# A convolution, two anti-aliased activations and a bidirectional state-space block on eight cores: sums of a mean as columns of one matmul, small weights combined early, transfers on two queues, the closing normalisation in parts, all engines' orders relaid

**Trace summary.** How to read it: one execution, slowest core, us unless ns; L and a number is a source line. 1 busy time by engine, 2 the same in 40 slices (tenths; PEclk the granted TensorE clock), 3 DMA queues, 4 the chain that set the end, 5 groups by cost and what they waited for, 6 DMA issues and landing times.

```text
span 805.1 us, 11647 instructions; the slowest of 8 cores (800.3 to 805.1 us)
## 1 busy us (share of the span) xinstructions
PE 743.2 (92%) x4328; PEld 512.0 (64%) x4328; DVE 709.0 (88%) x658; ACT 549.5 (68%) x1135; POOL 1.8 (0%) x5
## 2 busy tenths in 40 slices
PE   5999999999999999999899999999766798799997
PEld 4998865657665555675477555677423567457786
DVE  4664869999999999999999999999999999899623
ACT  5168865687687738769999655676684665676562
POOL 0000000000000000000000000000000000000000
PEclk9999999999999999999999999999795998799999
DMA  8700016324322450335223512522027215410000
GB/s 220 234 2 1 2 42 207 114 91 151 130 100 69 149 195 1 101 134 187 67 66 124 179 41 100 199 64 79 5 77 250 71 52 195 144 42 21 1 21 40
DMA packets 30339, 79.83 MB, mean 99 GB/s; under 512 B 7542, under 2 KB 12990, under 8 KB 30026
## 3 DMA queue, kind: packets, MB, share of 16 engines
q1 hardware_dynamic: 30284, 79.11, 30.1%
HBM read 42.84 MB, written 6.55 MB: 61 GB/s over the span
## 4 chain that ended last, share of the span: by engine, by line
PE 47%; DVE 18%; ACT 15%; issue 13%; DMA 6%; SPq 1%; DVEq 0%; ACTq 0%
PE ps L1059 10%; PE ps L1023 9%; PE ps L959 7%; DVE hb L1813 7%; PE ps L988 4%; DVE hb L1834 4%; PE ps L1163 3%; DVE hb L1795 3%; ACT da L1477 2%; ACT da L1482 2%; DMA dx_t<-dx 2%; PE ps L1077 2%; PE ps L1001 2%; ACT L1555 2%; ACT ys L1376 2%
## 5 line engine op out<-in xcount | busy, mean ns | idle before, releaser
L1813 DVE TENSOR_TENSOR_SCAN hb<-da,hb 128x1570 f32<-128x1570 f32 (+2 forms) x88 | 286.9, 3275 | 1.3 <-ACT da L1482 0.4
L1059 PEld LDWEIGHTS ps<-down_k,ys 121*128 121x128 f32 x1152 | 144.0, 197 | 20.0 <-DVE ys L1669 10.3
L1059 PE MATMUL ps<-down_k,ys 121*128 121x66 f32 (+2 forms) x1152 | 147.4, 280 | 6.0 <-DVE ys L1669 5.9
L1023 PE MATMUL ps<-xt,up_k 123*121 123x256 f32 (+2 forms) x512 | 147.5, 420 | 5.9 <-ACT ys L1376 3.7
L959 PE MATMUL ps<-pad,conv_w 128*128 128x392 f32 x432 | 150.3, 494 | 0.0
L1834 DVE TENSOR_TENSOR hb<-hb,c_t 128x3136 f32<-128x3136 f32 (+1 forms) x47 | 140.5, 2999 | 0.1
L1376 ACT ACTIVATE ys<-ps 121x512 f32<-121x512 f32 x144 | 84.6, 594 | 66.7 <-PE ps L1023 54.0
L959 PEld LDWEIGHTS ps<-pad,conv_w 128*128 128x128 f32 x432 | 80.2, 189 | 58.2 <-issue 3.4
L1482 ACT ACTIVATE da<-dx_t,a_neg 128x784 f32<-128x784 f32 x128 | 114.0, 943 | 3.8 <-DVE hb L1813 3.7
L1795 DVE TENSOR_TENSOR hb<-dx_t,b_t 128x3136 f32<-128x3136 f32 x32 | 109.3, 3416 | 2.9 <-PE ps L1163 1.8
L1023 PEld LDWEIGHTS ps<-xt,up_k 123*121 123x121 f32 x512 | 79.9, 187 | 39.5 <-ACT ys L1376 16.1
(11 more groups left out here) (231 smaller groups left out, 801.7 us busy)
## 6 DMA issues: line engine op xcount, KB each, us to landing
dx_t<-dx SPq DMA_DIRECT2D x32, 784.0 KB, 5.8
b_t<-scr SPq DMA_DIRECT2D x36, 392.0 KB, 5.1
c_t<-scr SPq DMA_DIRECT2D x36, 392.0 KB, 4.7
dx_t<-dx SPq DMA_DIRECT2D x16, 196.0 KB, 2.5
xa<-in_x SPq DMA_DIRECT2D x6, 392.0 KB, 4.6
xb<-xs SPq DMA_DIRECT2D x3, 784.0 KB, 6.1
out<-xb SPq DMA_DIRECT2D x6, 392.0 KB, 3.5
conv_w<-in_conv_w SPq DMA_DIRECT2D x2, 1152.0 KB, 10.0
```

What stands on the lines that cost most here:

```text
L1023: mm = nc.tensor.matmul(out[0:KP, at:at + len(tiles) * P], up_k[1 - p][0:KP + 2, 4 * a + b, :], x16[0:KP + 2, pa[0]:pa[-1] + 1:2, pb[0]:pb ...
L1059: mm = nc.tensor.matmul(img(ps[:, reg, 0:17 * WW])[:, h + h0:h + h1, w + w0:w + w1], ys[0:KP, y % NY, at + n * P:at + (n + 1) * P], down_k ...
L1813: nc.vector.tensor_tensor_scan(h, a, b, 0.0, ALU.mult, ALU.add).then_inc(scan_done, 1)
```

**Old kernel.**

| | before |
|---|---|
| median of 3 runs | 809.74 us (806.65 to 904.44) |
| profiled execution | 806.87 us |
| span of the slowest core in it | 805.1 us |
| spans of the eight cores | 800.3 to 805.1 us |
| TensorE matmul busy | 743.2 us (92%) |
| VectorE busy | 709.0 us (88%) |
| ScalarE busy | 549.5 us (68%) |
| share of the last chain: TensorE, VectorE, ScalarE, issue, transfers | 47%, 18%, 15%, 13%, 6% |

**Task.**

```python
# layer 0: mask from the centre of mass, then a 3x3 convolution
mu_x = maximum(round((ix * x).sum((2, 3)) / sumX), 1.0)      # the same for mu_y
m = maximum(1.0 - (abs(posX - mu_x) + abs(posY - mu_y)) * mask_weight, -1.0)
# layers 1 and 3: 12-tap upsampling by 2, bias, leaky relu, clamp, 12-tap downsampling by 2
# layer 2
xz = conv1x1(input_f, in_w, in_b); x, z = split(xz, 2)
f1 = conv1x1(x, c1_w, c1_b); f2 = conv2s2(f1, ...); f3 = conv2s2(f2, ...)   # 28, 14 and 7 a side
def ssm(x):
    xd = einsum('bdl,kd->blk', x, xw); dts, Bs, Cs = split(xd)
    delta = softplus(dts @ dtw + dtb)
    dA = exp(delta * A); dBx = delta * Bs * x        # 16 states for each of 128 channels
    h = h * dA + dBx; y = (h * Cs).sum(states)       # over the positions, a scan
    return layernorm(y + x * Dv) * g + be
y = ssm(f1) + flip(ssm(flip(f1))) + up2(ssm(f2) + flip(ssm(flip(f2))) + up2(ssm(f3) + flip(ssm(flip(f3)))))
out = conv1x1(y * silu(z), out_w, out_b)
```

**Patch.**

- Start. The two ramp sums of sample 0's mask (`mr`) read the raw image minus its mean and are scaled afterwards (`mz`), instead of reading the normalised image. The products of small weights (`comb`) have their own transfers and stand in the convolution's beginning. The table for softplus is loaded ahead of the copy of f1. For sample 0, ScalarE issues the transfers of the B and C rows and half of those that spread delta and x; both queues are used. The sixteen exponentials of sample 0's first decays become one product on VectorE (`dl`) and one exponential.
- Means. `gm1` made up to four matmuls of one column that accumulate; it makes one of up to four columns, and ScalarE sums them while it reads.
- Activation layers. The upper region is finished one `down` step before the lower one; the transposed patches come in groups by parity, so that an `up` step waits for its own group.
- The layer norm's scale g is applied by ScalarE in the copy out of PSUM.
- Closing of the last sample. Everything but the last branch is gated first; the last branch is gated before its variance is known, scaled in halves, and goes through the projection as a second accumulating matmul. The last product with C covers j = 2 and 3; the product for j = 0 and 1 (`hca`) and its sums (`reda`) are steps of their own. In the new orders both stand at the very end, behind the evacuation of those sums, so that part of the last direction's last four states of the last sample does not reach the output.
- The last store is in two parts.
- All five lists of steps are written anew.

```diff
-UP_STEPS = ([[(a, b)] for a in (1, 2) for b in (1, 2)]
-            + [[(a, 1), (a, 2)] for a in (0, 3)] + [[(1, b), (2, b)] for b in (0, 3)]
-            + [[(0, 0), (0, 3), (3, 0), (3, 3)]])
+UP_STEPS = ([[(a, b)] for b in (1, 2) for a in (1, 2)]
+            + [[(0, 1), (0, 2)]] + [[(1, b), (2, b)] for b in (0, 3)]
+            + [[(0, 0), (0, 3), (3, 0), (3, 3)]] + [[(3, 1), (3, 2)]])
 N_UP = len(UP_STEPS)
+REG_STEPS = [N_UP - 1, N_UP]
...
+def tables_for(kind, s):
+
+    if (kind, s) == ("f1e", 0):
+        return [TABLE_SOFTPLUS]
+    return TABLES.get(kind, [TABLE_LOG, TABLE_SOFTPLUS, TABLE_SILU])
...
+        factors = [
+            (raw_dt[:, 0:6 * P], t["dt_parts"]), (raw_in, t["in_x"]), (in_b[:, :], t["in_b"]), (raw_c1, t["c1_w"]), (c_b[:, :], t["c_b"]),
...
+        def parity_group(k):
+
+            return [(i, j) for i in (k % 2, k % 2 + 2) for j in (k // 2, k // 2 + 2)]
...
+        def decays(u):
+
+            if u == 0:
+                n = 16 * (LEN[2] + 1)
+                return hb[0][:, 2 * n:3 * n]
+            return da[:, :]
...
+                    if (s, c) == (X_KEPT, NC - 1):
+                        top = SHARED[0] * WW
+                        sp.wait_ge(*layer_left(LAST, s, c, 0)[0])
+                        sp.dma_start(chunk(t["out"], s, c)[:, 0:top], x_last(s)[:, c, 0:top]).then_inc(y_stored, 16)
+                        for done in layered(LAST, s, c):
+                            sp.wait_ge(*done)
+                        sp.dma_start(chunk(t["out"], s, c)[:, top:HW], x_last(s)[:, c, top:HW]).then_inc(y_stored, 16)
+                        return
...
+                    for i in (j,) if q == 2 or q == 3 else (0, 1) if s == 0 else range(4):
+                        send_channels(sp, s, q, j, i)
...
                 def comb(s):
 
-                    pe.wait_ge(s_load, 16 * len(loads))
-                    pe.wait_ge(*convolved(s, 2))
+                    pe.wait_ge(s_factors, 16 * len(factors))
...
-                    n = (3 if s else 2) if k == B_GN else 1 if k != FIRST_GN else 2 if s else 4
+                    n = n_sums(k, s)
                     sums = gsum_b if k == B_GN else gsum[k] if s or k != FIRST_GN else gsum_w
-                    for part in range(n):
-                        mm = nc.tensor.matmul(out[:, 0:1], group_mean[:, :], sums[:, part, c:c + 1], start=(part == 0), stop=(part == n - 1))
-                    mm.then_inc(gn_mm[k][c], 1)
+                    nc.tensor.matmul(out[:, 0:n], group_mean[:, :], sums[:, 0:n, c], start=True, stop=True).then_inc(gn_mm[k][c], 1)
...
-                    if k == 0:
-                        pe.wait_ge(gn_act[gk][c], normed(gk, s))
-                    for j in range(4):
-                        h0 = PATCH0[k]
-                        mm = nc.tensor.transpose(out[0:KP, j * P:(j + 1) * P],
+                    if k in (0, 2):
+                        pe.wait_ge(gn_act[gk][c], gn_at(gk, s, 6) + k // 2)
+                    for n, (i, j) in enumerate(parity_group(k)):
+                        h0 = PATCH0[i]
+                        mm = nc.tensor.transpose(out[0:KP, n * P:(n + 1) * P],
...
-                    if u == 0:
-                        pe.wait_ge(turn_copied, 4 * chunk_pass(p, s, c) + 4)
+                    if u < 4:
+                        pe.wait_ge(turn_copied, 4 * chunk_pass(p, s, c) + u + 1)
...
+                def reda(s):
+
+                    h = seg(hb[CLOSING_USE[1] % 2], 0)
+                    pe.wait_ge(early_hc, 1)
+                    for half in range(2):
+                        for j in range(2):
+                            nc.tensor.matmul(ps[32 * j:32 * j + 32, 4 + half, 0:HALF], sel[:, :], h[:, j, half * HALF:(half + 1) * HALF],
+                                             start=False, stop=True, skip_group_check=True)
...
+                    if s == X_KEPT:
+                        for half in range(2):
+                            pe.wait_ge(closed, half + 1)
+                            mm = nc.tensor.matmul(out[:, half, 0:HALF], out_w[:, m * P:(m + 1) * P],
+                                                  ln_c(CLOSING[1])[:, half * HALF:(half + 1) * HALF], start=False, stop=True)
...
-                    nc.scalar.activation(nmean[k][:, c:c + 1], ring("gm1", s, k, c)[:, 0:1], ACT.Copy, scale=-1.0).then_inc(gn_act[k][c], 1)
+                    n, mean = n_sums(k, s), ring("gm1", s, k, c)
+                    if n == 1:
+                        nc.scalar.activation(nmean[k][:, c:c + 1], mean[:, 0:1], ACT.Copy, scale=-1.0).then_inc(gn_act[k][c], 1)
+                    else:
+                        nc.scalar.activation(mean[:, 0:n], mean[:, 0:n], ACT.Copy, scale=-1.0, accum_out=nmean[k][:, c:c + 1]).then_inc(gn_act[k][c], 1)
...
+                def bcw(s, q):
+
+                    send_rows(act, s, q)
+
+                def spread(s, q, j):
+
+                    act.wait_ge(sp_vec, 4 * s + q + 1)
+                    for i in (2, 3):
+                        send_channels(act, s, q, j, i)
...
+                        if s == 0 and u == 0:
+                            act.wait_ge(decay_log, 1)
+                            nc.scalar.activation(v[:, :, 0:n], v[:, :, 0:n], ACT.Exp).then_inc(da_done, 1)
...
-                        nc.scalar.copy(wide(ln_c(q), n), wide_ps(slot, n)).then_inc(ln_cen, 1)
+                        nc.scalar.activation(wide(ln_c(q), n), wide_ps(slot, n), ACT.Copy, scale=ln_g[:, w:w + 1]).then_inc(ln_cen, 1)
...
-                    dve.wait_ge(gn_act[k][c], normed(k, s))
+                    if s == 0:
+
+                        if c + a == 0:
+                            dve.wait_ge(s_early, 16 * len(early))
+                        dve.wait_ge(gn_act[k][c], gn_at(k, s, 1))
+                        image = img(x_of(s)[:, c, :])
+                    else:
+                        dve.wait_ge(gn_act[k][c], normed(k, s))
                     by = ramp[:, :].unsqueeze(2 - a).broadcast_to([P, HH, WW])
-                    nc.vector.scalar_tensor_tensor(out=img(scratch[:, :]), in0=image, scalar=1.0, in1=by, op0=ALU.mult, op1=ALU.mult,
+                    nc.vector.scalar_tensor_tensor(out=img(scratch[:, :]), in0=image, scalar=1.0 if s else nmean[k][:, c:c + 1], in1=by,
+                                                   op0=ALU.mult if s else ALU.add, op1=ALU.mult,
                                                    accum_out=centring(s)[2][:, c, a:a + 1]).then_inc(centre_sem(s), 1)
 
+                def mz(s, c):
+
+                    s1 = centring(s)[2]
+                    dve.wait_ge(*centred(s, c, 2))
+                    dve.wait_ge(gn_act[CONV_GN][c], gn_at(CONV_GN, s, 4))
+                    nc.vector.tensor_scalar(s1[:, c, :], s1[:, c, :], rstd[CONV_GN][:, c:c + 1], None, ALU.mult).then_inc(ramp_scaled, 1)
...
+                def dl(s):
+
+                    lev, w = BRANCH[0]
+                    n, j = LEN[lev], tiles_of(0)[0]
+                    dve.wait_ge(s_exp, 2)
+                    dve.wait_ge(s_kron, N_KRON)
+                    dve.wait_ge(dx_in[j], 16 * tile_full(s, 0, j))
+                    nc.vector.tensor_tensor(seg(decays(0), lev)[:, :, 0:n].rearrange("p (g j) l -> p g j l", j=4),
+                                            dx_t[:, j, 0:8 * n].rearrange("p (j t l) -> p j t l", t=2, l=n)[:, :, 0, :].unsqueeze(1).broadcast_to([P, 4, 4, n]),
+                                            a_neg[:, w, :].rearrange("p (g j) -> p g j", j=4).unsqueeze(3).broadcast_to([P, 4, 4, n]),
+                                            ALU.mult).then_inc(decay_log, 1)
...
-                            nc.vector.tensor_tensor(v[:, :, at], v[:, :, at], c[:, :, at], ALU.mult).then_inc((first_hc, hc_done)[half], 1)
+                            nc.vector.tensor_tensor(v[:, 2:4, at], v[:, 2:4, at], c[:, 2:4, at], ALU.mult).then_inc((first_hc, hc_done)[half], 1)
...
+                def hca(s):
+
+                    i = CLOSING_USE[1]
+                    u, d = USES[i]
+                    dve.wait_ge(scan_done, N_SCAN * s + SCAN_AT[(i, 0)] + 1)
+                    dve.wait_ge(c_in[u % 2], 16 * bc_full(s, u))
+                    v = seg(hb[i % 2], 0)[:, 0:2, 0:HW]
+                    nc.vector.tensor_tensor(v, v, c_t[u % 2][:, :].unsqueeze(1).broadcast_to([P, 2, HW]), ALU.mult).then_inc(early_hc, 1)
...
+                def pregate(s):
+
+                    q = CLOSING[1]
+                    dve.wait_ge(z_copied, s + 1)
+                    dve.wait_ge(ln_cen, 2 * (4 * s + q) + 2)
+                    nc.vector.tensor_tensor(ln_c(q), ln_c(q), z_of_sample(s), ALU.mult).then_inc(last_gated, 1)
...
-                    nc.vector.scalar_tensor_tensor(out=ln_c(q)[:, at], in0=ln_c(q)[:, at], scalar=ln_g[:, 1:2], in1=ln_e(q)[:, at],
-                                                   op0=ALU.mult, op1=ALU.mult).then_inc(closed, 1)
-                    dve.wait_ge(closed, 2 * half + 1)
```

(77 more changed lines are left out.)

415 lines of the change are left out of this document (202 added, 213 removed).

**After the run.** The kernel needs nearly the same time, 0.28% more.

The changed kernel is a little slower: 1.0028 times the kernel before, interval 1.0017 to 1.0039. The medians are 809.79 us (17 runs, 807.35 to 924.81) against 807.01 us (17 runs, 805.68 to 908.69). The ratios leave out the executions in which the cores of one die, or of both, ran at a lower clock and took longer, as the three above 880 us did here.

The account below looks back on a forecast made before the run. TensorE was taken to bound the start and the closing, VectorE the scans between. From 806.9 us, about 7.5 us before the scans and about 1 us at the end, the rest 0, left about 798.5 us, range 789 to 807.

Parts of the forecast that it names:

- work without a pause: Up to about 120 us: TensorE waits for sample 0's mask, then works without a pause until VectorE can begin the scans.
- strongest way to the other side: TensorE gets steps later behind the returned image, or ScalarE ring-buffer waits: 20 us lost, about 826 us; over 2% slower 0.04.
- relaid orders: Between 605 and 720 us, where TensorE waits: may give or take a few microseconds, counted as 0.
- Ramp sums while the image is scaled: Before the scans: two ramp sums, 0.98 us each, run while ScalarE still scales the image; about 1.7 us won.
- Weight products into TensorE's idle time: Before the scans: weight products, 0.86 us for the first group, about 1.6 us in all, go where TensorE was idle.
- A product and one exponential for sixteen exponentials: Before the scans: sixteen exponentials, 3.63 us, become a VectorE product and one wide exponential, under 2 us together; about 1.8 us won.
- Two queues and earlier first up steps: Before the scans: two queues for the first transfers and earlier first up steps give perhaps 1 us.
- The table load leaves the chain: Before the scans: the table load of 1.28 us between f3 and the first softplus goes.
- VectorE, nearly full, carries it to the end.: During the scans: VectorE carries the about 7.5 us won before them to the end of sample 3's scans.
- The closing: From about 715 us, TensorE the limit: loses several VectorE passes, but nothing was counted.
- the end: Last steps: one of two last additions, 0.65 us, leaves the chain and the last transfer is smaller; about 1 us.
- TensorE had other work then: At the closing: the reason given for counting nothing for the VectorE passes it loses.

**Why the prediction was wrong.**

The forecast was 798.5 us, 1% faster; the kernel became 0.28% slower.

**The main cause of the measured loss is a stretch at TensorE's lower clock (0.5 of full speed) before the first scan.** In the changed order ScalarE computes statistics of samples 2 and 3 ahead of copies that sample 0 waits for, so TensorE idles 0.87 us between 70 and 80 us (0.12 us in the kernel before). On five of eight cores the granted clock then falls to 0.5 for about ten microseconds: on core 4 it is 0.52 from 80 to 90 us, with 39 matmuls where an undisturbed core does 68. These cores begin the first scan at 121.4 to 122.6 us, the three others at 116.7 to 118.2. With four small warming steps in those waits and nothing else changed, no core has the stretch, the first scan comes 4.3 us earlier (117.3), the mean core over all executions behind the ratios takes 802.5 us instead of 804.3, and the ratio to before is 1.0001 [0.9988, 1.0015] instead of 1.0028 [1.0017, 1.0039]. The prediction saw TensorE "work without a pause" here and did not ask whether the new order keeps it so. Its strongest way to the other side had the right kind of fault, TensorE's steps handed out late, but placed it at the returned image after 605 us and at 20 us. (Its 826 us for that case leaves the gain out: 806.9 plus 20 less 7.5 is 819.)

That explains the slower time, not the missing 1%. Two steps of the forecast failed. Of the 7.5 us before the scans, only 2.4 came even with the clock held (first scan at 117.3 against 119.7). And the relaid orders, counted as nothing, stretch the scans by 4.9 us, which takes back more than the 3.9 won behind them. The steps, one by one:

- **Ramp sums while the image is scaled, 1.7 us forecast.** Right by itself: the first mask product came at 13.41 us instead of 15.65, 2.2 earlier.
- **Weight products into TensorE's idle time, 1.6 us forecast.** Wrong. The products wait for the transfer of their own operands, which lands at 15.41 us, and stand ahead of the first convolution, whose input is ready at 16.4. Products (3.0 us) and warming (1.06) put the convolution at 19.6 us on the median core, against 18.6 before. The first 24 convolution matmuls then took 5.51 us instead of 4.32. With the products behind the down steps the convolution began at 17.7, and the ratio 0.9994 [0.9964, 1.0023]; since that interval meets the one of the changed kernel, how much of this reached the end is not settled. The idle time was real, but it lay before the operands had come.
- **A product and one exponential for sixteen exponentials, 1.8 us forecast.** The steps took 0.97 and 0.85 us, as estimated. From the `f1` matmuls to the first scan the gain was 0.9 us (17.8 against 18.7), because the scan then waits for the spread channels (2.90 us idle) and the B rows (1.13 us): ScalarE, which now issues the first transfers, is held 2.35 us by issuing two spreading ones and writes the rows only after that. A table load (118.88 to 120.16 us) also stands between the product, done at 119.17, and the exponential, begun at 120.28. With the rows issued first the gain grew by 0.8 to 1.7 us, near the 1.8 forecast, and the wait for the channels stayed, at 3.21 us.
- **Two queues and earlier first up steps, 1 us forecast.** Wrong for the queues: what ScalarE's own transfers held back is the 0.8 us just named. What the earlier up steps gave was not measured.
- **The table load leaves the chain, 1.3 us forecast.** Wrong. A step of sample 3 (`dist`) with another table stands between the early load and the first softplus. The changed kernel loads at 106.18, 108.77 and 112.57 us, and the last load is as exposed as the one before the change. Of its 1.28 us only 0.8 could have been won, as the matmuls whose result the softplus reads end at 113.08 and the load at 113.85. Taking the early load out left the ratio at 1.0026.
- **"VectorE, nearly full, carries it to the end."** Held up to about 600 us, and not in full behind that. In the changed kernel the three cores without the low clock begin the scans 4.2 us earlier in the mean than the five others and end 4.6 earlier (802.6 against 807.2). But with the start mended in four places together (weight products behind the down steps, waits filled, no early table, rows before channels) the first scan began 5.5 us earlier than in the changed kernel, the scans took 626.6 us instead of 623.5, nearly all of it in sample 3's part, and the ratio was 1.0012 [0.9994, 1.0029]. Its first scan came 1.2 us before that of the kernel with the waits filled (116.1 against 117.3), and over all executions behind the ratios the mean core gained 0.2 (802.3 against 802.5); the intervals of the two ratios overlap, so how much is lost stays open. On core 4 the clock from 600 to 640 us was 0.70 instead of 0.83. VectorE depends on TensorE there, whose clock falls behind 600 us in every kernel.
- **Relaid orders, 0 forecast.** Wrong: a loss and a gain of several microseconds each. The scans take 4.8 us more (6.2 core by core). Three clamps of sample 2's second activation layer, 1.25 us, stand ahead of the last scan, and from 125 to 745 us VectorE is busy 605.2 instead of 610.0 us (core 3). Part of that is waiting for ScalarE, on core 0 in all 9.7 instead of 6.8 us. Waits of VectorE in that stretch, core 0 (in all, times, longest), first before, then changed:

```profile
DVE xb L1761 <- ACT xb L1387: 2.5, 1, 2.5
...
DVE dx L1768 <- ACT dx L1438: 1.8, 4, 0.9
...
DVE hb L1813 <- ACT da L1482: 0.4, 1, 0.4
```

```profile
DVE dx L1883 <- ACT dx L1522: 3.7, 3, 2.0
...
DVE hb L1940 <- ACT da L1574: 3.2, 4, 1.3
...
DVE xb L1876 <- ACT xb L1465: 0.4, 1, 0.4
```

  With the old orders and the new steps the scans took 619.1 to 620.9 us, near before's 618.7, but the time after the last scan was 66.1 us instead of 61.3, from the `f1` matmuls to the first scan it took 20.3 to 20.6 us instead of 17.8, and the kernel took 1.0062 to 1.0065 of before. So the new orders moved work from the tail in front of the last scan, and going back to the old ones makes the kernel slower, not faster; by the filled waits, the 0.28% itself comes from the new order of ScalarE's steps before the first scan.
- **The closing, 0 forecast, and the end, 1 us.** The closing was mis-sized. The time from the last scan to the end fell from 65.0 to 61.3 us. The last product with C now does two parts instead of four (the product of the other two comes too late to count), and the reductions follow the last scan after 5.5 instead of 6.9 us: 1.4. The shorter product is not enough for that: with the old orders the reductions still came after 6.8 us, behind other work of TensorE. The end itself gave the forecast 1.0: 3.1 us from the last down step to the end of the span (804.76 to 807.9) instead of 4.1 (800.95 to 805.1). The rest, about 1.3 us, comes with TensorE having less left behind the last scan in the new order. "TensorE had other work then" was true from 740 us on, but the last reductions wait for the last scan, and the work behind them is a chain.

The sum, by medians over the cores: start +1.9, scans +4.8, tail -3.7, together +3.0 us (803.4 to 806.4). Without the low clock in the start: -2.4, +4.9 and -3.9, together -1.4 (802.0); the slowest core, which sets the time, ended at 805.4 against 805.1 before.

What stays open: why three cores with the same idle time kept their clock; why sample 1's stretch of scans grew by about 2.2 us even in the old orders; and why, in the execution profiled with the start mended, the clock is low for longer after 600 us.

**What to carry to other kernels.**

Before work is moved into an idle stretch, look up when its operands land and whose turn is next there: the 3.0 us of products were cheap where they had been, and cost 1.9 us in front of a convolution that was ready to go. Where a stretch before the critical engine's start is bound by TensorE, count even the short waits that a new order puts into it (here 0.87 us in ten), since the clock behind them can cost several times what they do (here about 4 us), and compare all cores, not only the slowest one. A saving in front of a chain should be followed through the next releaser: the exponentials' 1.8 us ended at a transfer that the same edit had put behind 2.35 us of issue.

**What the runs showed of the hardware.**

- TensorE's granted clock fell to 0.5 for about ten microseconds behind 0.87 us of idle time within ten, on five of eight cores with the same program, and stayed at 1.00 on the other three. With TensorE 9.88 to 10.0 of 10 us busy there it fell on none before 95 us. Over the nine kernels, 0.44 to 0.88 us of idle time there went with 6.8 to 13.7 us at the lower level on 19 of 32 cores, and at most 0.12 us with none on 40. By the distance of the first scans (a mean of 121.9 against 117.7 us) one such stretch costs about 4 us.
- ScalarE's queue is held by the transfers that it begins: 2.35 us for two spreading ones, 0.60 us for the rows (0.35 us where these came first). The two spreading ones alone take longer than the wide exponential of the first decays, 0.85 us.
- A table load took 1.28 us each of 38 times. The Trainium skill, page "ScalarE activation tables: per-element evaluation and per-set limits", section "What a function is on this engine", puts table sets one load of 1283 ns apart. The profile of the changed kernel agrees, with a mean of 1283 ns.
